# GpSimd's copy of the patches first in a period, and a joint step's scores ahead of its turned scores

### Which function is being tuned?

```python
h = tok(x, W, b, class_token, pos_embed)             # 64 images: 28x28 patches -> 64 tokens of 128
h = concat([h, txt(x_txt, ...)], axis=1)             # + class token + 128 text tokens = 193 rows
h = h + attn(layernorm(h), ...)                      # 8 heads; softmax(q k' scale - |qp - kp|^2 pscale) v
h = h + ffn(layernorm(h), ...)                       # 64 experts, top 2, 256 slots each, + shared expert
h = h + s4(layernorm(h), ...)                        # a state space layer as a convolution
h = h + moe(layernorm(h), ...)                       # 8 experts, top 2
```

### Which lines change?

GpSimd's list in the token phase is put in another order: the copy of the patches comes first, then the eight sends without a break, then `rstd`, then the multiplication that picks the slots, and the residual behind it. In TensorE's joint step the four score tiles are issued first, under the waits for `q`, `k` and the maxima; the four turned tiles follow under the waits for the shifted `q` and the exponentials. Before, the two kinds took turns, with all four waits ahead of them. The semaphore of the scores is now signalled ahead of the turned tiles' waits.

```diff
-            def send(x, n, xf, sli):
-            ...
-            def send_first(x, xf, sli, count):
+            def send_rows(x, xf, sli):
                 pool.wait_ge(slot_ready, done(x))
                 pool.nop(nofuse=True)
-                for n in range(count):
-                    send(x, n, xf, sli)
-
-            def send_rest(x, xf, sli, start):
-                for n in range(start, 2 * TILES):
-                    send(x, n, xf, sli)
+                for n in range(2 * TILES):
+                    G.indirect_dma_start(
+                        out=d["buf1"], out_offset=bass.IndirectOffsetOnAxis(ap=sli[:, n:n + 1], axis=0),
+                        in_=xf[:, n % TILES, :], in_offset=None,
+                        bounds_check=SLOTS1 - 1, oob_is_err=False).then_inc(scattered, 16)
...
             def body(r, has, par):
-                if has(5):
-                    send_first(r - 5, xf2[par(5)], sli2[par(5)], 3)
                 if has(0):
                     patches(r)
                 if has(5):
-                    send_rest(r - 5, xf2[par(5)], sli2[par(5)], 3)
+                    send_rows(r - 5, xf2[par(5)], sli2[par(5)])
                 if has(0):
                     rstd(r)
-                    residual_in(r)
                 if has(4):
                     slot_chosen(r - 4, ohk2[par(4)])
+                if has(0):
+                    residual_in(r)
                 if has(3):
                     rstd2(r - 3)
...
                     pe.wait_ge(mx_ready, part(8, x, j))
+                    for t in two:
+                        c = HALF * b + ROWS * t
+                        for n in two:
+                            head = slice(64 * e + 32 * n, 64 * e + 32 * n + 32)
+                            a = T.matmul(ask[0:ROWS, n, HALF * t:HALF * t + SEQ], lhsT=q_2[p][head, g, c:c + ROWS],
+                                         rhs=k_2[p][head, g, HALF * b:HALF * b + SEQ], start=True, stop=True)
+                    a.then_inc(s_mm, 1)
                 if answers:
                     if j % 4 == 0:
                         pe.wait_ge(q2_ready, part(2, y, g + 1))
                     pe.wait_ge(exp_ready, part(8, y, j))
-                for t in two:
-                    c = HALF * b + ROWS * t
-                    if asks:
-                        for n in two:
-                            head = slice(64 * e + 32 * n, 64 * e + 32 * n + 32)
-                            a = T.matmul(ask[0:ROWS, n, HALF * t:HALF * t + SEQ], ...)
-                    if answers:
+                    for t in two:
+                        c = HALF * b + ROWS * t
                         for n in two:
                             head = slice(64 * f + 32 * n, 64 * f + 32 * n + 32)
                             s = T.matmul(ans[0:ROWS, n, HALF * t:HALF * t + HALF], lhsT=k_2[1 - p][head, g, c:c + ROWS],
                                          rhs=q_2[1 - p][head, g, HALF * b:HALF * b + HALF], start=True, stop=True)
-                if asks:
-                    a.then_inc(s_mm, 1)
-                if answers:
                     s.then_inc(st_mm, 1)
```

More of the change, by code:

```diff
@@ L787, in joint @@
                     pe.wait_ge(exp_ready, part(8, y, j))
-                for t in two:
-                    c = HALF * b + ROWS * t
-                    if asks:
-                        for n in two:
-                            head = slice(64 * e + 32 * n, 64 * e + 32 * n + 32)
-                            a = T.matmul(ask[0:ROWS, n, HALF * t:HALF * t + SEQ], lhsT=q_2[p][head, g, c:c + ROWS],
-                                         rhs=k_2[p][head, g, HALF * b:HALF * b + SEQ], start=True, stop=True)
-                    if answers:
+                    for t in two:
+                        c = HALF * b + ROWS * t
                         for n in two:
```

### What did one profiled run look like?

The page is one execution under the profiler, slowest core; times in us unless marked ns, Lnnn a source line. Parts: engine busy times, 40 slices in busy tenths (PEclk is TensorE's granted clock), DMA queues, the critical chain, the costliest instruction groups (busy, mean ns, idle before and its releaser), DMA issues. The chain is left out here.

```text
span 4300.9 us, 51684 instructions
## 1 busy us (share of the span) xinstructions
PE 2183.4 (51%) x14012; PEld 1350.5 (31%) x14013; DVE 1950.6 (45%) x5846; ACT 1062.7 (25%) x2444; POOL 2506.7 (58%) x1345
## 2 busy tenths in 40 slices
PE   3978777888878755433333333332259996000000
PEld 2845444555545434211121111121125553000000
DVE  3026666666666523555555555555234443111111
ACT  0026455555555323111101010111024443000000
POOL 0002555656666623888888888888410002888887
PEclk9969888988899678555555555555579998555555
DMA  4710000000000044111111111111011111111111
GB/s 167 278 52 9 16 15 14 14 10 11 9 8 6 4 124 120 19 20 21 20 21 20 21 20 21 21 20 20 11 41 59 59 57 45 31 32 31 31 31 30
DMA packets 357484, 167.70 MB, mean 39 GB/s; under 512 B 224567, under 2 KB 342793, under 8 KB 353980
## 3 DMA queue, kind: packets, MB, share of 16 engines
q0 software_dynamic: 229376, 51.48, 8.2%
q1 hardware_dynamic: 111420, 107.23, 7.6%
q10 hardware_dynamic: 16640, 8.39, 0.6%
HBM read 103.83 MB, written 62.62 MB: 39 GB/s over the span
## 5 line engine op out<-in xcount | busy, mean ns | idle before, releaser
L694 POOL DMA_INDIRECT scratch_buf<-xf,slot_i x256 | 559.0, 2184 | 379.8 <-issue 193.5
L1690 POOL DMA_INDIRECT scratch_buf<-s_xg,s_slot_i x256 | 562.8, 2199 | 110.2 <-issue 87.8
L1674 POOL DMA_INDIRECT s_gathered<-scratch_y,s_slots x256 | 555.7, 2171 | 100.0 <-issue 66.6
L2330 POOL DMA_INDIRECT o_gathered<-scratch_y,o_slots x256 | 552.4, 2158 | 97.9 <-issue 69.3
L1273 DVE TENSOR_REDUCE maxima<-scores 97x4 f32<-97x772 f32 x256 | 246.0, 961 | 263.4 <-PE scores L793 263.2
L1760 PE MATMUL s_tr_ps<-cst,s_xg 97*128 97x97 f32 x128 | 29.0, 381 | 554.3 <-DVE s_xg L1945 554.3
L2348 DVE SCALAR_TENSOR_TENSOR o_rows<-o_gathered,o_wts,hres 97x128 f32<-97x128 f32 x128 | 36.5, 347 | 558.7 <-DMA o_gathered<-scratch_y,o_slots 281.2
L2325 POOL COPY o_slots<-slots 97x8 int32 x32 | 6.4, 200 | 463.1 <-PEq L2304 462.9
L798 PE MATMUL turned<-q,k 32*97 32x194 f32 x2048 | 262.3, 379 | 0.9 <-ACT probs L1121 0.9
L793 PE MATMUL scores<-k,q 32*97 32x193 f32 x2048 | 259.5, 376 | 2.8 <-DVE maxima L1273 2.1
L1740 PE MATMUL s_conv_ps<-toep,s_xn 97*128 97x194 f32 x128 | 61.3, 583 | 368.6 <-DVE s_xn L1907 325.7
(11 more groups left out here) (379 smaller groups left out, 5443.2 us busy)
## 6 DMA issues: line engine op xcount, KB each, us to landing
patches<-in_xpat SPq DMA_DIRECT2D x16, 2432.0 KB, 9.0
t_rows<-scratch_buf SPq DMA_DIRECT2D x204, 64.0 KB, 1.8
scratch_y<-t_out SPq DMA_DIRECT2D x51, 256.0 KB, 2.3
scratch_buf<-zrow SPq DMA_DIRECT2D x8, 1024.0 KB, 28.1
x_rows<-scratch_buf SPq DMA_DIRECT2D x16, 512.0 KB, 4.3
scratch_y<-x_out ACTq DMA_DIRECT2D x16, 512.0 KB, 6.3
scratch_buf<-xf,slot_i POOLq DMA_INDIRECT x256, 5.2
x_w<-in_w SPq DMA_DIRECT2D x16, 256.0 KB, 6.2
```

The costliest lines, as they stand in the source:

```text
L694: G.indirect_dma_start(out=d["buf1"], out_offset=bass.IndirectOffsetOnAxis(ap=sli[:, n:n + 1], axis=0), in_=xf[:, n % TILES, :], in_offset ...
L1674: nc.gpsimd.indirect_dma_start(out=ga[:, n, :], out_offset=None, in_=d["y1"], in_offset=bass.IndirectOffsetOnAxis(ap=sl[:, n:n + 1], axis= ...
L1690: nc.gpsimd.indirect_dma_start(out=d["buf2"], out_offset=bass.IndirectOffsetOnAxis(ap=sli[:, n:n + 1], axis=0), in_=xg[:, n % TILES, :], i ...
L2330: nc.gpsimd.indirect_dma_start(out=ga[p][:, n, :], out_offset=None, in_=d["y2"], in_offset=bass.IndirectOffsetOnAxis(ap=sl[p][:, n:n + 1], ...
```

### How long did it take before?

| what | value |
|---|---|
| time before, median of 3 runs | 4298.73 us (4294.48 to 4303.96) |
| the profiled execution, its own time | 4302.76 us |
| the profiled execution, span | 4300.9 us |
| PE busy | 2183.4 us, 51% |
| DVE busy | 1950.6 us, 45% |
| ACT busy | 1062.7 us, 25% |
| POOL busy | 2506.7 us, 58% |
| L694, the sends of the token phase | 256 indirect DMAs, 559.0 us busy, 2184 ns each |
| L793, scores | 2048 matmul records, 376 ns each |
| L798, turned | 2048 matmul records, 379 ns each |

### Faster or slower?

About level: a run takes 0.13% less time than it did.

The kernel with the change takes 4297.24 us (median of 20 runs, 4290.81 to 4303.94), the kernel before 4303.06 us (median of 20 runs, 4294.48 to 4309.23). The ratio is 0.9987, with a 95% interval of 0.9981 to 0.9993: faster by 5.8 us, 0.13%. The profiled execution's span is 4296.0 us.

What follows compares the result with a forecast made beforehand. GpSimd's list was taken to close each of 32 token-phase periods of 37.6 us. A gain of 1.3 - 0.4 - 0.5 = 0.4 us a period, some 13 us in all, gave 4286 us, range 4235 to 4328.

Steps and rivals of the forecast that it cites:

- the middle case: Whole kernel: a time within 0.2% of the kernel before, chance 0.21.
- a larger gain: Whole kernel: faster by over 0.2%, chance 0.53.
- TensorE's wait for the copied patches: Token phase: this wait, 2.7 us a period, goes; alone it gains little, as TensorE only comes earlier to the `xh` wait.
- The saving on the closing chain: Token phase: the copy between the sends (about 0.2 us) and most of VectorE's 1.23 us shift go, 1.3 us a period.
- the clock's give-back: TensorE from transposes to `slot_i`: longer `xh` waits make half clock usual, costing 0.4 us a period more on the mean.
- the 0.5 us for splitting the joint steps: TensorE's joint steps: scores and turned tiles apart take some 0.5 us more than eight matmuls side by side in 0.9.
- The forecast's picture of the period: Token phase: eight sends from `slot_i` to `rstd`, about 23.6 us, then `rstd` to next `slot_i`, about 14.4; period 37.6 us.

### Why the prediction had the direction right and the gain more than twice too large

The main cause of the measured outcome: the change shortened the chain that closes a period of the token phase by 1.17 us (0.15 in the sends, 1.02 between GpSimd's `rstd` and TensorE's transposes of `xh`, the normed rows that ScalarE writes), and gave 0.94 us of it back, because TensorE now waits 5.1 instead of 2.8 us for `xh` and runs the first part of the closing stretch, from the transposes to `slot_i`, at half its clock more often (the granted clock over that stretch has a mean of 0.80, before 0.89). What is left is 0.22 us a period; the kernel gained 5.8 us of 4303.

Point by point:

- The forecast was 4286 us, 13 us less than the 4298.73 us then known. Measured were 4297.24 us against 4303.06, 5.8 us or 0.13% less, inside the range. By the bound of 0.2% this is the middle case, which had been given a chance of only 0.21, while 0.53 went to a larger gain.
- The forecast said that TensorE's wait for the copied patches goes and that this gains little by itself. The first was right, the second too mild: with the copy's place changed alone the kernel took 4330.8 us, 34 us more than the kernel before beside it. The wait at the patches, 2.9 us a period, held TensorE back so that it came to `xh` with a shorter wait and a faster clock. Without it the wait for `xh` was 6.6 us on the mean of 27 periods instead of 2.8, and the stretch from the transposes to `slot_i` grew from 10.18 to 11.40 us.
- The saving on the closing chain (the copy out of the sends, and a shorter shift), 1.3 us in the forecast, measured 1.17. VectorE's shift of four values per row fell from 1.23 to 0.16 us when GpSimd's residual stopped running beside it. With the residual's place changed alone the kernel took 4276.18 us, 21 us less than the kernel before beside it, ratio 0.9943 (0.9924 to 0.9962): this one line is the whole gain of the change and brought about four times as much without the copy's move. The Trainium skill, "SBUF — State Buffer", section "🔬 SBUF: two separate sides", states that a VectorE operation with two inputs in SBUF and a GpSimd operation that reads SBUF lock the same ports for a whole instruction, and that the one that starts first holds the other up. The trace agrees: before, the residual started 0.04 us ahead of the shift, and they ended at 1026.14 and 1026.16 us.
- The term that was sized wrong is the clock's give-back: "0.4 us a period more on the mean" measured 0.94. Before, 14 of 27 periods waited at most 1.15 us for `xh` and had their `slot_i` 8.98 to 9.40 us after the transposes; the other 13 waited 2.25 us or more and took 10.45 to 12.37. After, 23 of 27 waited 2.5 us or more and took 10.55 to 12.73. On the mean the short waits before had 9.11 us and the others 11.33, so each period that changes sides costs 2.2 us; ten of 27 make 0.8 us a period, most of the 0.94. The mechanism was in the forecast, but its 0.4 us is worth about five of 27 periods: by this estimate the number that it would catch was put at half. That it is the clock and not another wait was shown by keeping TensorE busy, in the changed kernel, with matmuls that compute nothing used: the stretch fell from 11.12 to 9.36 us, the mean granted clock over it rose from 0.80 to 0.97, and the kernel took 4261.06 us, ratio to the kernel before 0.991 (0.9894 to 0.9927). The Trainium skill, "TensorE: Matmul & The Clock Gate", section "What's actually happening", calls the throttled state the default and says that activity releases it; here the rows show 0.50 behind a wait of 7.50 us and 1.00 behind one of 0.90.
- The other wrong term is the 0.5 us for splitting the joint steps. Scores and turned tiles were expected to run one after the other; the turned tiles start 0.03 us behind the scores and run beside them, 0.93 us for the eight matmuls as against 0.92. GpSimd's order alone, without the split, had a ratio of 0.9993 (0.9982 to 1.0004), not to be told from the whole change. The early signal of the scores came with the split and was not tried apart from it; the two together gave nothing beyond what that interval leaves open. The two wrong sizes, 0.54 too little and 0.5 too much, nearly cancelled, and that the sum came out near is luck in this; the remaining difference, 0.4 forecast to 0.22 measured, also holds the 0.13 us by which the saving was set too high.
- The forecast's picture of the period was read a little off: it put the eight sends at 23.6 us on the mean and the rest at 14.4, which add up to 38.0 and not to its 37.6. The means of 27 periods are 23.17, 14.32 and 37.48 us. The sum does not use them.
- Whether the effects add up is not shown. By the medians the residual's place is worth 21 us with the copy behind three sends and 34 us with the copy first (4330.8 to 4296.45 us); by the recorded ratios it is 0.0057 and 0.0071, and the intervals, some 0.002 to either side of each, leave room for no difference. In the single executions profiled, `rstd` to the transposes fell by about 1 us in both, while the stretch behind them grew by 0.27 us in the one and fell by 0.53 in the other.

### What carries over to other kernels?

When a wait of an engine is removed ahead of a later wait that ends on another engine's chain, the idle time only moves; look at what runs behind the place it moves to. Here the closing stretch on TensorE began at half its clock there, and 2.3 us more of waiting cost 0.9 us a period. A tiny operation that takes 1.2 us beside a neighbour on GpSimd and 0.15 us without it is worth a look first: moving that neighbour by one place brought 21 us alone.

### What did the runs show of the hardware that was not expected?

- Six unused matmuls a period, 4.4 us of work (2.87 and 1.57 us), made the changed kernel some 0.8% faster (36 us less than the kernel before), although they delayed the transposes by 0.7 us a period on the mean.
- Matmuls on other row groups need not be issued in turns to run side by side: four score tiles issued first, then four turned tiles, overlapped as fully as in turns (0.93 and 0.92 us for the eight). The first records of the turned tiles, which are issued behind all four score tiles, start at 1014.50 us; the last records of the score tiles start at 1015.04.
- The slowing of VectorE beside GpSimd's residual did not vanish with the residual's move, it found another victim: the first sum of the second norm's statistics, 0.17 us before, took 0.93 us beside the residual, ending at 1024.73 us, the residual at 1024.70. It lies off the closing chain there: VectorE stood idle for 2.10 us for the next scores later in the period, until 1028.27 us.
- Open: every tenth of the 256 sends of the token phase starts late, with no releaser shown. Where it is not the first of its period (19 of the 256) it starts 3.05 to 4.83 us behind the end of the instruction before it in the kernel before, where the others take 0.2 to 0.3 us; so three periods of every five hold such a send. It is the same in the traces of all six kernels, and its cause was not tried.
